# A two-layer transformer kernel: the second layer's queries, keys and values as three float32r products, and the ends of four phases reordered

**Profiler page.** The page is one execution under the profiler, slowest core; times in us unless marked ns, Lnnn a source line. Parts: engine busy times, 40 slices in busy tenths (PEclk is TensorE's granted clock), DMA queues, the critical chain, the costliest instruction groups (busy, mean ns, idle before and its releaser), DMA issues. The chain is left out here.

```text
span 2178.5 us, 27853 instructions
## 1 busy us (share of the span) xinstructions
PE 1989.8 (91%) x8864; PEld 1114.1 (51%) x8864; DVE 1300.6 (60%) x3992; ACT 774.8 (36%) x1403; POOL 411.5 (19%) x387
## 2 busy tenths in 40 slices
PE   7878999999999999876499999998899999999997
PEld 5734444444444444345255566664346555555556
DVE  6544555646465655673788888863555555554453
ACT  5123444445444444421233333333122332332322
POOL 2121000000001000521422221122122321321221
PEclk9788999999999999955699999999999999999998
DMA  9263232322223231328311111112001001010010
GB/s 296 76 181 101 74 108 63 116 87 89 92 92 127 77 98 30 98 100 292 94 53 44 44 44 49 44 45 60 15 5 44 20 30 39 20 37 28 20 39 29
DMA packets 108493, 163.40 MB, mean 75 GB/s; under 512 B 21304, under 2 KB 69400, under 8 KB 108232
## 3 DMA queue, kind: packets, MB, share of 16 engines
q1 hardware_dynamic: 90040, 114.50, 16.5%
q0 software_dynamic: 14096, 43.01, 6.5%
q10 hardware_dynamic: 4224, 4.19, 0.7%
HBM read 108.14 MB, written 52.97 MB: 74 GB/s over the span
## 5 line engine op out<-in xcount | busy, mean ns | idle before, releaser
L1028 DVE TENSOR_REDUCE nm<-MX 128x2 f32<-128x1024 f32 x256 | 312.9, 1222 | 281.6 <-PE MX L912 281.1
L828 ACT ACTIVATE PT<-EX 128x512 f32<-128x512 f32 x512 | 277.6, 596 | 100.9 <-PE EX L900 98.7
L1671 PE MATMUL gp<-gate,xT 128*128 x568 | 258.0, 597 | 0.6 <-ACT xT L1617 0.6
L2189 DVE TENSOR_TENSOR pm<-S,wd 128x512 f32<-128x512 f32 (+3 forms) x256 | 113.7, 486 | 156.6 <-PE S L2060 156.3
L1671 PEld LDWEIGHTS gp<-gate,xT 128*128 128x128 f32 x568 | 103.5, 192 | 104.2 <-issue 104.2
L900 PEld LDWEIGHTS EX<-Qs,Ks 50*128 50x128 f32 x512 | 49.4, 190 | 186.3 <-issue 90.2
L925 PE MATMUL AV<-PT,V 128*32 128x512 f32 x1024 | 143.0, 633 | 0.3 <-ACT OT L863 0.3
L900 PE MATMUL EX<-Qs,Ks 50*128 50x512 f32 x512 | 132.7, 515 | 9.6 <-DMA Qs<-nmp 5.0
L1679 PE MATMUL yp<-lin,hidT 128*128 x568 | 134.5, 380 | 2.8 <-ACT hidT L1634 2.8
L912 PE MATMUL MX<-Ks,Qs 48*128 48x512 f32 x512 | 117.2, 452 | 17.1 <-DVE nm L1028 17.0
L960 PE MATMUL WB<-xeT,W 128*128 128x512 f32 x256 | 126.4, 627 | 5.1 <-DVEq L1051 4.3
(11 more groups left out here) (386 smaller groups left out, 3330.5 us busy)
## 6 DMA issues: line engine op xcount, KB each, us to landing
W<-in_W POOLq DMA_DIRECT2D x16, 1024.0 KB, 6.9
scratch_parts<-parts SPq DMA_DIRECT2D x32, 512.0 KB, 3.7
Qs<-scratch_parts SPq DMA_DIRECT2D x192, 64.0 KB, 2.2
Ks<-scratch_parts SPq DMA_DIRECT2D x192, 64.0 KB, 2.2
scratch_ys<-ysb SPq DMA_DIRECT2D x71, 128.0 KB, 1.7
gate<-in_gate SPq DMA_DIRECT2D x16, 512.0 KB, 12.1
x_all<-in_x SPq DMA_DIRECT2D x8, 512.0 KB, 9.0
Wt<-in_Wt SPq DMA_DIRECT2D x8, 512.0 KB, 6.3
```

The source lines that it names most:

```text
L828: A(PT[:, t % 2, 2 * p + e, :], EX[:, (4 * t + 2 * p + e) % 3, :], ACT.Exp).then_inc(e_done, 1)
L1028: v.tensor_reduce(nm[:, g % 2, :, s], MX[:, :, :], AX.X, ALU.max, negate=True).then_inc(max_taken, 1)
L1671: mm = M(gp[:, g, :], xT[:, c, :], gate[:, c, ds(e, 1), g * HID:(g + 1) * HID].squeeze(1), start=(c == 0), stop=(c == C - 1))
L2189: V.tensor_tensor(pm[:, t % 2, e, 0:n], S[:, (2 * t + e) % 3, 0:n], weights(b, c), ALU.mult).then_inc(p_ready, 1)
```

**Starting point.**

- time, median of three runs: 2176.49 us (2169.01 to 2177.78)
- the profiled execution, its own time: 2180.22 us
- its span in the trace: 2178.5 us
- PE, DVE, ACT, POOL busy: 1989.8, 1300.6, 774.8, 411.5 us
- qk products (L2104): 123.2 us busy
- first product of h, of three (L2122): 47.2 us busy
- hTl subtraction, 128x512 to float32r (L2216): 825 ns for one
- hid activation, 128x512 (L2013): 689 ns for one
- phase 5: from about 1504 us to the end

**Task.**

```python
# second layer, attention (B, N, D = 8, 512, 256; 8 heads of 64; FF = 1024)
xn1 = layernorm(x, ln1_g, ln1_b)
pot = xn1 @ w_pot + b_pot
V, gamma = pot[..., 0], softplus(pot[..., 1]) + 0.1
x = x + bk_core_diag(V, gamma) @ w_bk + b_bk       # two continued fractions over the tokens
xn2 = layernorm(x, ln2_g, ln2_b)
q, k, v = split(xn2 @ w_qkv + b_qkv)               # w_qkv: 256 x 1536
# per head: W_t = exp(-gamma_t*0.01) * W_{t-1} + 0.1 * outer(k_t, v_t);  heb_t = q_t @ W_t
x = x + hebbian_scan(q, k, v, gamma) @ w_out + b_out
xn3 = layernorm(x, ln3_g, ln3_b)
x = x + gelu(xn3 @ w_ff1 + b_ff1) @ w_ff2 + b_ff2
# around it: xn = layernorm(x); x = x + attention(xn) + experts(xn)
# first layer: softmax attention of 16 heads with 64 "splats", then 8 experts, one for each token
```

**Change tried.** Phase 5: the weight is split into a high part `Wqh` and a low part `Wql`, in six pieces, before the first batch; the turned x is written to `hid`, copied to `xT2h`, and the rest goes to `xT2l`; qk and v are three float32r products for each float32 one. The table of shares has t2 in units 1 and 2, qk in 4, 6, 9 to 12, 14 and 15, v in 13 to 15 and the last v (vl) in the next batch's unit 0; unit 3 has none. There is one value buffer in place of two. The Green term and the norm of the second batch come ahead of the first batch's v on VectorE. The raw weight lies in `x_all` and the scratch of phase 3 gets a buffer of its own. Phase 1: the squares of the splats and the turn of the splat table come ahead of the second batch's moments and the first batch's norm. Phase 2: the first products wait for one load of three, the flow product for the other two. Phase 4: the Green columns, the first moments and the stores of the fractions come one turn of the loop earlier.

```diff
@@ -157,7 +157,7 @@
...
 
-        sb("Wqkv", [P, D // P, 3 * HW])
+        G["Wqkv"] = G["x_all"][:, :, :].rearrange("p t d -> p (t d)")[:, 0:D // P * 3 * HW].rearrange("p (c n) -> p c n", c=D // P)
         sb("cols", [P, D // P, 4])
@@ -323,11 +323,11 @@
...
                 power(0)
-                power(1)
                 for tile, pattern, first, down in ((wgt, [[-1, E]], E, 0), (eno, [[1, E]], 0, 0), (row_no, [[1, P]], 0, 0),
...
                            allow_small_or_imprecise_dtypes=True).then_inc(rows_const, 1)
+                power(1)
                 pool.wait_ge(tables_ready, 1)
@@ -352,9 +352,9 @@
...
 
-                normed(0)
                 act.wait_ge(spl_turned, 1)
                 A(RW[:, :, 0:S], tp[:, 1, :, 0:S], ACT.Copy, scale=-2.0).then_inc(spl_ready, 1)
+                normed(0)
                 for i in range(B + 2):
@@ -506,11 +506,10 @@
...
                 scales(0)
-                moments(1)
                 ve.wait_ge(w_in, 16 * NW)
                 ve.wait_ge(spl_ready, 1)
+                V.tensor_tensor(sqs[:, :, :], RW[:, :, 0:S], RW[:, :, 0:S], ALU.mult).then_inc(sq_ready, 1)
                 link(V.tensor_scalar(srow[:, 2, :], srow[:, 0, :], -1.0, 1e-6, ALU.mult, ALU.max))
-                V.tensor_tensor(sqs[:, :, :], RW[:, :, 0:S], RW[:, :, 0:S], ALU.mult).then_inc(sq_ready, 1)
                 link(V.tensor_tensor(srow[:, 3, :], srow[:, 0, :], srow[:, 2, :], ALU.max))
@@ -519,6 +518,7 @@
...
                 V.tensor_scalar(srow[:, 4, :], gap[:, 0:S], 0.25, None, ALU.mult).then_inc(tables_ready, 1)
+                moments(1)
                 ve.wait_ge(tables_ready, 1)
@@ -686,6 +686,7 @@
...
         nbg_ready, ones_ready, vones_ready = (sem(n) for n in ("nbg_ready", "ones_ready", "vones_ready"))
+        splats_loaded = sem("splats_loaded")
         in_loaded, W1_in, W2_in, xe_in = sem("in_loaded"), sem("W1_in"), sem("W2_in"), sem("xe_in")
@@ -716,8 +717,8 @@
...
                     sp.dma_start(xnTb[:, :, :], T["xnT"][b]).then_inc(in_loaded, 16)
-                    sp.dma_start(inflb[:, :], T["inflT"][b]).then_inc(in_loaded, 16)
-                    sp.dma_start(decb[:, :], T["dec"][b]).then_inc(in_loaded, 16)
+                    sp.dma_start(inflb[:, :], T["inflT"][b]).then_inc(splats_loaded, 16)
+                    sp.dma_start(decb[:, :], T["dec"][b]).then_inc(splats_loaded, 16)
 
@@ -933,7 +934,7 @@
...
                         if kind == "q" and n == 0:
-                            pe.wait_ge(in_loaded, 48 * (b + 2))
+                            pe.wait_ge(in_loaded, 16 * (b + 2))
                         for c in range(C):
@@ -945,6 +946,7 @@
...
                     elif kind == "f":
+                        pe.wait_ge(splats_loaded, 32 * (b + 2))
                         mm = M(out, decb[:, n * P:(n + 1) * P], inflb[:, :], start=True, stop=True)
@@ -1166,7 +1168,7 @@
...
 
-        spare = G["Wqkv"][:, :, :].rearrange("p c n -> p (c n)")
+        spare = sb("spare3", [P, 12 * D])
         yT = spare[:, 0:2 * C * N].rearrange("p (k c n) -> p k c n", k=2, n=N)
@@ -1525,9 +1527,9 @@
...
         Wf2 = area[:, 2 * HW // P * N:3 * HW // P * N].rearrange("p (f n) -> p f n", n=D)
-        xh0 = area[:, 0:J * D].rearrange("p (j d) -> p j d", d=D)
+        xh0 = area[:, 3 * J * D:4 * J * D].rearrange("p (j d) -> p j d", d=D)
         gcol, anti, dcol, wbk = G["gcol"], G["anti"], G["dcol"], G["wbk"]
-        TURN_F, FB, ADD_F = NS - 4, NS - 2, NS - 2
+        TURN_F, FB = NS - 5, NS - 3
         sq = sb("sq", [2 * B, 2])
@@ -1566,7 +1568,7 @@
...
                         sp.dma_start(G["cols"][:, c, k:k + 1], column(T[name][c * P:(c + 1) * P])).then_inc(next_in, 16)
-                sp.dma_start(G["Wqkv"][:, :, :], T["w_qkv"].rearrange("(c p) n -> p c n", p=P)).then_inc(next_in, 16)
+                sp.dma_start(G["Wqkv"], T["w_qkv"].rearrange("(c p) n -> p c n", p=P)).then_inc(next_in, 16)
                 sp.dma_start(Wf1, T["w_ff1"].rearrange("(c p) n -> p c n", p=P)).then_inc(next_in, 16)
@@ -1594,12 +1596,12 @@
...
                         pool.wait_ge(b_in, 16)
-                    if i == NS - 3:
+                    if i == NS - 4:
                         pool.wait_ge(z_ready, 1)
...
                                 nc.gpsimd.dma_start(T["cf"][way, c], z[way * B:(way + 1) * B, c, :]).then_inc(z_out, 16)
-                    if i == NS - 2:
+                    if i == NS - 3:
                         pool.wait_ge(z_out, 64)
@@ -1756,7 +1758,7 @@
...
 
-                def first_norm():
+                def first_moments():
                     for j in range(J):
@@ -1764,6 +1766,8 @@
...
                     V.tensor_scalar(rv0[:, 0, :], mv0[:, :, 1], 1e-5, None, ALU.add).then_inc(var0_ready, 1)
+
+                def first_norm():
                     ve.wait_ge(rs0_ready, 1)
@@ -1773,9 +1777,11 @@
...
                     product(i)
-                    if i == NS - 2:
+                    if i == NS - 3:
                         green_columns()
                         first_green()
+                    if i == NS - 2:
+                        first_moments()
                     if i == NS - 1:
@@ -1813,10 +1819,10 @@
...
                 s for f in range(1, FT) for s in (("h", f), ("y", f - 1))) + (("y", FT - 1),)
-        full = {0: (("t2", 0), ("wo", 0)), 1: (("t2", 1), ("wo", 1)), 2: (("v", 0), ("qk", 0)), 3: (("v", 1), ("qk", 4)), 4: (("v", 2),),
-                5: (("v", 3), ("t3", 0), ("t3", 1)), 6: (("qk", 1),), 7: (("h", 0), ("qk", 5)), 8: (("h", 1), ("y", 0)),
-                9: (("h", 2), ("y", 1)), 10: (("h", 3), ("y", 2)), 11: (("h", 4), ("y", 3), ("qk", 2)), 12: (("h", 5), ("y", 4), ("qk", 6)),
-                13: (("h", 6), ("y", 5)), 14: (("h", 7), ("y", 6), ("qk", 3)), 15: (("y", 7), ("qk", 7))}[u]
+        full = {0: (("vl", J - 1), ("wo", 0)), 1: (("t2", 0), ("wo", 1)), 2: (("t2", 1),), 3: (), 4: (("qk", 0),), 5: (("t3", 0), ("t3", 1)),
+                6: (("qk", 4),), 7: (("h", 0),), 8: (("h", 1), ("y", 0)), 9: (("h", 2), ("y", 1), ("qk", 1)), 10: (("h", 3), ("y", 2), ("qk", 5)),
+                11: (("h", 4), ("y", 3), ("qk", 2)), 12: (("h", 5), ("y", 4), ("qk", 6)), 13: (("h", 6), ("y", 5), ("v", 0)),
+                14: (("h", 7), ("y", 6), ("v", 1), ("qk", 3)), 15: (("y", 7), ("v", 2), ("qk", 7))}[u]
         return tuple(s for s in full if (b + 1 < B if s[0] in ("t2", "qk", "v") else b > 0))
@@ -1843,10 +1849,9 @@
...
         hebT = area[:, 3 * HP * N:4 * HP * N].rearrange("p (m n) -> p m n", n=N)
-        v_odd = sb("v_odd", [P, J, HW])
-        vt = (area[:, 2 * HP * N:3 * HP * N].rearrange("p (j n) -> p j n", n=HW), v_odd[:, :, :])
+        vt = area[:, 2 * HP * N:3 * HP * N].rearrange("p (j n) -> p j n", n=HW)
         Wf2 = area[:, 2 * HP * N:3 * HP * N].rearrange("p (f n) -> p f n", n=D)
-        xh0 = area[:, 0:J * D].rearrange("p (j d) -> p j d", d=D)
+        xh0 = area[:, 3 * J * D:4 * J * D].rearrange("p (j d) -> p j d", d=D)
         Wf1 = area[:, 3 * HP * N:4 * HP * N].rearrange("p (c n) -> p c n", n=F)
@@ -1857,7 +1862,8 @@
...
         xh2, xh3 = sb("xh2", [P, J, D]), sb("xh3", [P, J, D])
-        xT2 = sb("xT2", [P, C, N])
+        xT2h, xT2l = sb("xT2h", [P, C, N], F32R), sb("xT2l", [P, C, N], F32R)
+        Wqh, Wql = sb("Wqh", [P, C, 3 * HW], F32R), sb("Wql", [P, C, 3 * HW], F32R)
         xT3h, xT3l = sb("xT3h", [P, C, N], F32R), sb("xT3l", [P, C, N], F32R)
@@ -1883,8 +1889,15 @@
...
         v_step, p_step = sem("v5_step"), sem("p5_step")
+        qkv_first, qkv_low, xT2_high, xT2_ready = (sem(n) for n in ("qkv_first", "qkv_low", "xT2_high", "xT2_ready"))
         w_high, w_low, xT3_high, xT3_ready, x_in = (sem(n) for n in ("w_high", "w_low", "xT3_high", "xT3_ready", "x5_in"))
         NW = 1
+
+        PIECES = 3 * C
+        assert 3 * HW == 3 * N
+
+        def piece(i):
+            return i // 3, slice(i % 3 * N, (i % 3 + 1) * N)
 
@@ -1990,10 +2003,13 @@
...
                         wait_filled(act, w)
+                        if b >= 2:
+                            act.wait_ge(h_ready, (b - 1) * FT)
+                        A(hid[:, n, :], bank(w), ACT.Identity, scale=cols[:, n, 0:1], bias=cols[:, n, 1:2]).then_inc(freed[w % 2], 1)
+                        wait_freed(act, w)
                         if b >= 0:
-                            wait_filled(act, place["qk", b - 1, 2 * HP - 1])
-                            wait_filled(act, place["v", b - 1, J - 1])
-                        A(xT2[:, n, :], bank(w), ACT.Identity, scale=cols[:, n, 0:1], bias=cols[:, n, 1:2]).then_inc(freed[w % 2], 1)
+                            wait_filled(act, place["vl", b, J - 1] if b else place["v", -1, J - 1])
+                        A(xT2h[:, n, :], hid[:, n, :], ACT.Copy).then_inc(xT2_high, 1)
                     elif kind == "qk":
@@ -2007,6 +2023,8 @@
...
                         wait_filled(act, w)
+                        if n < 2:
+                            act.wait_ge(xT2_ready, C * min(b + 2, B))
```

(54 more changed lines are left out.)

**Estimate beforehand.** The prediction took TensorE to bound phase 5. It summed -26 us (products), -6 (start of phase 5), -3 (earlier phases) and +7 (longer way of the turned x) to -28 us, giving 2148 us, between 2132 and 2165.

**After the run.** New time over old: 0.9897, so faster.

| | before | after |
|---|---|---|
| time, median of five runs | 2176.83 us (2169.01 to 2177.78) | 2153.13 us (2149.58 to 2157.01) |
| ratio, 95% interval | | 0.9897 (0.9881 to 0.9913) |
| the profiled execution, its own time | 2180.22 us | 2149.58 us |
| its span in the trace | 2178.5 us | 2147.8 us |
| PE, DVE, ACT, POOL busy | 1989.8, 1300.6, 774.8, 411.5 us | 1954.3, 1326.5, 787.8, 411.5 us |

The kernel became 23.7 us faster by medians, 1.0%.

A forecast was written before the change was run, and what follows sets the result against it.

The forecast's parts named there:

- TensorE bounds phase 5: Fifth phase: TensorE busy 98.0 of 100 us; each share 1.81 to 1.50 us, 84 shares in the busy stretch save 26 us.
- The splits of the weight: First batch of phase 5: its twelve shares gain 3.7 us but wait about 4 us for six weight pieces; these cancel.
- Moving the second batch's norm: Start of phase 5: Green term and norm run beside the first products, saving 6 of TensorE's 7.73 us standstill.
- The earlier phases give 3 us: Before phase 5: 2 us from earlier squares for x's first turn, 1 from starting the first attention on one load.
- the experts' end: End of the experts, before phase 5: no gain, since the last norm ends before the last store.
- 1 us a batch is lost in unit 3: Phase 5: turned x passes ScalarE twice, VectorE once, without a share covering it; 1 us for seven batches, 7 us.
- The way to the other side: Phase 5, units 0 to 5: VectorE and ScalarE set the pace, 5 us lost per batch, no start gains; about 2184 us.

**Why the prediction came out as it did.**

The measured outcome, 23.7 us less, has one main cause: queries, keys and values cost TensorE less as three float32r products than as one float32 product. With the products alone put back to float32, and all else as changed, the kernel took 2182.77 us against 2153.13, 29.6 us more. In the profiles its phase 5, the attention of the second layer, is 23.6 us longer; what lies ahead of phase 5 is the same code in both, and there the clock at the end of phase 2 alone made 7 us between the two profiles. So the products are worth 24 to 30 us. The rest of the change gives 7.3 us in the first four phases (alone: 2169.82 against 2177.13) and takes 13.0 us in phase 5 by medians (2182.77 against 2169.82), 8.9 us by the profiles. The three steps by medians, -7.3 - 29.6 + 13.0 = -23.9 us, add up by construction, since each kernel is compared with the next one; their sum proves nothing by itself.

The forecast was 2148 us, from 26 us for the products, 6 for the start of phase 5, 3 for the earlier phases, and 7 against. The measured 2153.13 lies in its range. Step by step:

- *TensorE bounds phase 5, and a share (one 512-column piece of queries, keys or values) saves 0.31 us.* Right. The run with the float32 products gives 0.34 us a share: in a batch whose stops are subtracted the work fell from 77.78 to 73.66 us for twelve shares.
- *The splits of the weight, 4 us, and the shorter first shares cancel.* Roughly right. The first products waited 5.54 us where they had waited 0.96, so 4.6 us more.
- *Moving the second batch's norm gives 6 of 7.73 us.* Too much. The wait was mostly moved, not hidden: VectorE is one queue, and with the norm ahead of the values TensorE waits 4.73 us for a bank that VectorE has to empty. Putting the norm back cost 1.2 us in the profile and 4.7 us by medians, with ranges that overlap.
- *The earlier phases give 3 us, the experts' end nothing.* Too little: 7.3 us. By the traces, the last maxima of phase 2 came 2.0 to 4.9 us sooner in the six kernels with the new ends, near the 3 us forecast for phases 1 and 2. The step that failed is the experts' end, put at nothing because its last norm ends before the last store lands. Phase 4 became 2.4 to 4.2 us shorter. The last store did not come sooner: it was issued 12.6 us behind the last turn of tokens before and after. But from its issue to phase 5 it took 5.6 us before and 2.9 to 3.0 us in each of the six others. What changed there is that VectorE's last norm ended 0.4 us behind the issue of that store before, and ends 3.5 us ahead of it in the changed kernel. Which of the moved pieces does it is not shown, as they were only run together.
- *1 us a batch is lost in unit 3, where no share covers the longer way of the turned x.* This step failed in place, cause and size. The products alone should shorten a batch by 12 x 0.31 = 3.7 us; it became 1.3 us shorter (79.86 to 78.54), so 2.4 us were lost. The longer way costs 0.85 us in front of unit 5's scores. The larger loss is 2.48 us in front of unit 8's, where 0.33 stood before. There VectorE's two subtractions for the third norm's turned x, 1.41 us by themselves, take 3.97 us, because they now begin 1.71 us behind the start of GpSimd's two additions to the residual and no longer 3.77 us, and so meet both. That the emptier units 3 to 5 bring them forward is read from the order and was not run by itself. Behind four of the five stops of this kind the clock fell to its level of 1.2 GHz for most of 4 us, 1.5 us more each. With GpSimd's additions behind the subtractions and VectorE's additions of the experts' output a unit later the kernel took 2133.34 us, and a batch 74.43 us instead of 78.54.
- *The way to the other side: VectorE and ScalarE become the pace in units 0 to 5, 5 us a batch.* It did not happen in that size, and the largest stop came later, in front of unit 8. Its own terms, 26 us saved and 35 lost from 2176.49, give 2185.5 us rather than 2184.

So the total was close because terms missed in both directions, and that part is luck. Over all 96 shares the forecast had 29.7 us for the products, and 29.6 were measured by medians, 23.6 by the profiles. The earlier phases gave 7.3 us instead of 3. The rest of phase 5, that is the splits, the moved norm and the longer way of the turned x, was forecast at 4 - 6 + 7 = 5 us more and came out at 13.0 by medians, 8.9 by the profiles.

What stays open is why the clock falls behind four of these stops and not behind the first of them, and why it is 0.50 in some executions and 1.00 in others at the end of phase 2. The traces show both, and no run here was made for it. Open too is which of the moved pieces lets phase 5 start sooner behind the last store.

**What to carry to other kernels.**

A cheaper form of a product shortens the units around it, and so moves every other engine's work against it. Before counting the saved time, look at what two engines will now do at the same moment, above all a VectorE operation with two SBUF inputs beside a GpSimd one, and at whose result stands behind it in the same queue. When a fix removes a wait and the time hardly moves, look for the next wait of the same batch: here holding GpSimd's additions back gave 7.5 us, and moving VectorE's additions a unit later, which removed what the first step had moved, 12.3 us more (2145.61 to 2133.34). And compare phases by their own start and end before comparing spans.

**What the runs showed of the hardware.**

- Six float32r products of 512 columns take less of TensorE than two float32 ones: 1.47 us instead of 1.81 us from the start of the first to the next product.
- A VectorE subtraction of 128x512 from SBUF takes 0.68 us alone and up to 2.83 us beside a GpSimd addition of 128x1024; the pair took 1.41 us with none of the two additions beside it, and 2.16, 3.60 or 3.97 us when it began 3.77, 2.07 or 1.71 us behind the start of the first, and ended 1.2, 0.6 and 0.6 us behind the second.
- The same code at the end of phase 2 ran at a clock of 0.50 in two of the seven profiled executions, at 0.67 in one and at 0.95 to 1.00 in four, and the stretch from there to phase 4 took 150, 147 and 143 us. One trace of each kernel would have put 6 to 7 us down to the change.
